# First attention layer: the output turned behind the second transposes, value steps split five and seven, and fewer waits on GpSimd

### Which function is being tuned?

```python
h = jnp.maximum(_layernorm(x, axis=-1), 0.0)
q = h.reshape(n, 8, -1).transpose(1, 0, 2) * 64 ** -0.5
k = x2.reshape(n, 8, -1).transpose(1, 0, 2)
vv = v.reshape(n, 8, -1).transpose(1, 0, 2)
scores = jnp.einsum('hnd,hmd->hnm', q, k)
scores = jnp.where(adj > 0, scores, -9e15)
attn = jax.nn.softmax(scores, axis=-1)
x = x + jnp.einsum('hnm,hmd->hnd', attn, vv).transpose(1, 0, 2).reshape(n, -1)
```

### Which lines change?

GpSimd's ten instructions for a pair of groups (three copies, two maxima, two negated maxima, three copies) no longer each wait for the one before; there is one wait behind each kind, and the last three copies release ScalarE directly, each by one count. TensorE turns the output of the unit before last in round 2, behind the second transposes, and not in round 3; five flipped value steps follow it there in place of six, and seven are left for round 3 in place of six. ScalarE copies the output right behind the first exponential of the unit, one exponential and one mask edge earlier.

```diff
--- before.py
+++ after.py
@@ -378,7 +378,7 @@
         t_ps = ctx.enter_context(nc.psum_tensor("b_t_ps", [P, G8 * P], F32))
         o_ps = ctx.enter_context(nc.psum_tensor("b_o_ps", [P, 2, 512], F32))
         s = {n: sem("b_" + n) for n in (
-            "scores", "masked", "top", "max", "exp", "flipped", "turned", "evac", "pv", "o_copied", "den", "o_turned",
+            "scores", "masked", "brought", "top", "least", "max", "exp", "flipped", "turned", "evac", "pv", "o_copied", "den", "o_turned",
             "sums", "added", "conv", "edges", "far", "passed_sp", "passed_pe", "passed_dve", "passed_pool")}
         q_in = [sem(f"b_q_in{i}") for i in range(2)]
         key_in = [sem(f"b_key_in{i}") for i in range(2)]
@@ -581,28 +581,25 @@
                     return
                 cols = slice(2 * r, 2 * r + 2)
                 part = lambda i: slice(32 * i, 32 * i + 32)
-                n = [10 * r]
-
-                def link(ins):
-                    n[0] += 1
-                    ins.then_inc(s["top"], 1)
-                    pool.wait_ge(s["top"], u.at(40, n[0]))
-                    pool.sem_inc(s["passed_pool"], 1)
-
                 pool.wait_ge(s["masked"], u.at(G8, 2 * r + 2))
                 pool.sem_inc(s["passed_pool"], 1)
                 for i in range(1, 4):
-                    link(nc.gpsimd.tensor_copy(top[:, i], mx[part(i), u.j, cols]))
+                    nc.gpsimd.tensor_copy(top[:, i], mx[part(i), u.j, cols]).then_inc(s["brought"], 1)
+                pool.wait_ge(s["brought"], u.at(12, 3 * r + 3))
+                pool.sem_inc(s["passed_pool"], 1)
                 for c in range(2):
-                    link(nc.gpsimd.tensor_scalar(top[:, 0, c:c + 1], top[:, 1, c:c + 1], top[:, 2, c:c + 1],
-                                                 top[:, 3, c:c + 1], ALU.max, ALU.max))
+                    nc.gpsimd.tensor_scalar(top[:, 0, c:c + 1], top[:, 1, c:c + 1], top[:, 2, c:c + 1],
+                                            top[:, 3, c:c + 1], ALU.max, ALU.max).then_inc(s["top"], 1)
+                pool.wait_ge(s["top"], u.at(8, 2 * r + 2))
+                pool.sem_inc(s["passed_pool"], 1)
                 for c in range(2):
                     g = 2 * r + c
-                    link(nc.gpsimd.tensor_scalar(nm[part(0), u.j, g:g + 1], top[:, 0, c:c + 1], mx[part(0), u.j, g:g + 1],
-                                                 -1.0, ALU.max, ALU.mult))
+                    nc.gpsimd.tensor_scalar(nm[part(0), u.j, g:g + 1], top[:, 0, c:c + 1], mx[part(0), u.j, g:g + 1],
+                                            -1.0, ALU.max, ALU.mult).then_inc(s["least"], 1)
+                pool.wait_ge(s["least"], u.at(8, 2 * r + 2))
+                pool.sem_inc(s["passed_pool"], 1)
                 for i in range(1, 4):
-                    link(nc.gpsimd.tensor_copy(nm[part(i), u.j, cols], nm[part(0), u.j, cols]))
-                pool.sem_inc(s["max"], 1)
+                    nc.gpsimd.tensor_copy(nm[part(i), u.j, cols], nm[part(0), u.j, cols]).then_inc(s["max"], 1)
 
             def body(u):
                 for r in range(4):
@@ -706,11 +703,11 @@
                         total(u, -1)
                     if r == 2:
                         turn(u, -1, 1)
-                        for n in range(FLIP_STEPS // 2):
+                        turn_out(u, -2)
+                        for n in range(FLIP_STEPS // 2 - 1):
                             weigh(u, -1, n)
                     if r == 3:
-                        turn_out(u, -2)
-                        for n in range(FLIP_STEPS // 2, FLIP_STEPS):
+                        for n in range(FLIP_STEPS // 2 - 1, FLIP_STEPS):
                             weigh(u, -1, n)
 
             walk(pe, body, 2)
@@ -790,7 +787,7 @@
                 if not u.exists(du):
                     return
                 sl = (u.j + du) % 2
-                act.wait_ge(s["max"], u.at(4, 4 * du + g // 2 + 1))
+                act.wait_ge(s["max"], u.at(12, 12 * du + 3 * (g // 2) + 3))
                 nc.scalar.activation(z[:, sl, g, :], z[:, sl, g, :], ACT.Exp, bias=nm[:, sl, g:g + 1],
                                      accum_out=rs[:, sl, g:g + 1]).then_inc(s["exp"], 1)
 
@@ -833,9 +830,9 @@
                 exp(u, -1, 7)
                 copy_out(u, 0)
                 exp(u, 0, 0)
+                copy_o(u)
                 exp(u, 0, 1)
                 edges(u, 0)
-                copy_o(u)
                 far(u, 0)
                 exp(u, 0, 2)
                 copy_out(u, 1)
```

### Where does the old version spend its time?

The page is one execution under the profiler, slowest core; times in us unless marked ns, Lnnn a source line. Parts: engine busy times, 40 slices in busy tenths (PEclk is TensorE's granted clock), DMA queues, the critical chain, the costliest instruction groups (busy, mean ns, idle before and its releaser), DMA issues. The chain is left out here.

```text
span 4825.1 us, 140754 instructions
## 1 busy us (share of the span) xinstructions
PE 4659.0 (97%) x46341; PEld 2741.9 (57%) x46594; DVE 4565.7 (95%) x5242; ACT 3876.2 (80%) x6406; POOL 1220.8 (25%) x5135
## 2 busy tenths in 40 slices
PE   6999999999999999999897999999999999999999
PEld 3444444444444444444444666666666666666666
DVE  8999999999999999999788999999999999999998
ACT  5888866666666666666526999999999999999999
POOL 2555555555555555555300000000000000000000
PEclk8999999999999999999998999999999999999999
DMA  8555543323433234233332111322124111242120
GB/s 333 177 178 184 186 118 73 79 65 81 106 67 86 65 87 100 65 80 73 89 119 112 72 66 59 139 76 78 59 77 138 67 70 59 78 137 78 59 77 26
DMA packets 257486, 474.81 MB, mean 98 GB/s; under 512 B 52064, under 2 KB 150880, under 8 KB 232848
## 3 DMA queue, kind: packets, MB, share of 16 engines
q1 hardware_dynamic: 257424, 474.07, 32.6%
HBM read 406.42 MB, written 67.57 MB: 98 GB/s over the span
## 5 line engine op out<-in xcount | busy, mean ns | idle before, releaser
L794 ACT ACTIVATE b_z<-b_z,b_nm 128x1024 f32<-128x1024 f32 x1024 | 1168.1, 1141 | 551.4 <-POOLq L605 545.2
L745 DVE CUSTOM_DVE_ANT_0 b_z<-b_s_ps,mask 128x1024 f32<-128x1024 f32 x1024 | 1206.1, 1214 | 149.3 <-PE b_s_ps L628 147.7
L1147 ACT ACTIVATE d_z<-d_z,d_mx 128x1024 f32<-128x1024 f32 x1024 | 1174.7, 1147 | 36.5 <-DVE d_mx L1100 22.1
L1180 ACT ACTIVATE d_pt<-d_t_ps 128x1024 f32<-128x1024 f32 x1024 | 1042.1, 1018 | 31.5 <-PE d_t_ps L1017 31.5
L1017 PE MATMUL d_t_ps<-ident,d_z 128*128 128x128 f32 x8192 | 1035.2, 277 | 9.1 <-ACT d_z L1147 7.0
L628 PE MATMUL b_s_ps<-b_k,b_q 64*32 64x512 f32 x16384 | 1005.8, 598 | 13.5 <-DMA b_q<-queries 7.7
L1017 PEld LDWEIGHTS d_t_ps<-ident,d_z 128*128 128x128 f32 x8192 | 884.9, 141 | 215.6 <-issue 174.2
L1033 PE MATMUL d_o_ps<-d_pt,v 128*64 128x256 f32 x8192 | 997.5, 385 | 0.6 <-ACT d_pt L1180 0.6
L757 DVE STREAM_TRANSPOSE b_z<-b_z 128x1536 f32<-128x1536 f32 x512 | 908.5, 1774 | 5.1 <-ACT b_z L794 5.1
L1082 DVE SCALAR_TENSOR_TENSOR d_z<-d_f_low,f,d_f_bc 128x3072 f32<-128x3072 f32 x256 | 874.2, 3415 | 2.2 <-DMA d_f_low<-f 2.2
L1100 DVE CUSTOM_DVE_ANT_0 d_z<-d_z,mask,d_mx 128x3072 f32<-128x3072 f32 x256 | 873.5, 3412 | 0.2 <-DVE d_z L1082 0.2
(11 more groups left out here) (92 smaller groups left out, 3055.1 us busy)
## 6 DMA issues: line engine op xcount, KB each, us to landing
mask<-masks SPq DMA_DIRECT2D x128, 1024.0 KB, 6.7
mask<-masks SPq DMA_DIRECT2D x384, 256.0 KB, 6.8
b_adj<-in_adj SPq DMA_DIRECT2D x32, 2048.0 KB, 9.5
masks<-mask SPq DMA_DIRECT2D x128, 256.0 KB, 4.2
b_q<-queries SPq DMA_DIRECT2D x256, 64.0 KB, 2.6
d_f_bc<-f SPq DMA_DIRECT2D x8, 2048.0 KB, 6.9
d_f_low<-f SPq DMA_DIRECT2D x8, 1536.0 KB, 10.8
b_k<-in_keys SPq DMA_DIRECT2D x8, 1024.0 KB, 5.8
```

Of the source, the lines that this page charges most:

```text
L745: nc.vector.tensor_tensor_reduce(out=z[:, sl, g, :], in0=s_ps[:, bank:bank + 2, :].rearrange("p b n -> p (b n)"), in1=mask[:, slot, g, :], ...
L794: nc.scalar.activation(z[:, sl, g, :], z[:, sl, g, :], ACT.Exp, bias=nm[:, sl, g:g + 1], accum_out=rs[:, sl, g:g + 1]).then_inc(s["exp"], 1)
L1147: nc.scalar.activation(zc, zc, ACT.Exp, bias=mx[:, v8, 1:2], scale=-1.0, accum_out=rs[:, v8, e:e + 1]).then_inc(s["exp"], 1)
L1180: nc.scalar.activation(pt[:, b % PT - 1:b % PT + 1, :], t_ps[:, b % 4 - 1:b % 4 + 1, :], ACT.Copy).then_inc(s["evac"], 1)
```

### How long did it take before?

| | |
|---|---|
| time, median of three runs | 4822.25 us (4820.35 to 4823.34) |
| the profiled execution | 4827.19 us, span 4825.1 us |
| busy over the span | TensorE 4659.0 us (97%), VectorE 4565.7 us (95%), ScalarE 3876.2 us (80%), GpSimd 1220.8 us (25%) |
| exponential of a group (L794), mean, and the readout of its sum | 1.14 us, 0.19 us |
| copy of eight transposes out of PSUM (L803), mean | 1.01 us |
| copy of a unit's output (L811) | 0.36 us |
| masking of a group (L745), flip of two groups (L757), mean | 1.21 us, 1.77 us |
| one unit in the steady stretch (first transposes at 1002.03 us, those of the next unit at 1019.78 us) | 17.75 us |
| in that unit, start of the first transposes to start of the first value steps | 4.09 us |
| granted TensorE clock | 1.00 of full speed in all stretches of the first layer read here |

### What was expected?

The prediction took TensorE to bound the first layer, losing one wait for the exponentials, with the second layer untouched. It summed 4822 - 8 (steady stretch) - 20 (mask stretch) = 4794 us, range 4782 to 4814 us.

### Faster or slower?

Faster: a run takes 0.92% less time than it did.

With the change the kernel takes 4777.43 us (median of four runs, 4775.4 to 4779.31), against 4821.64 us for the kernel before on the same chip: a ratio of 0.9908, 95% interval 0.9893 to 0.9923, or 44.2 us.

A forecast was written before the change was run, and what follows sets the result against it.

The forecast's parts named there:

- What bounds the first layer: TensorE: First layer: TensorE sets the pace, busy 198.84 of 200 us in the steady stretch, 190.74 where masks are made.
- one wait: First transposes of a unit wait for its last two exponentials: 27.3 us in the early stretch, 7.3 us later.
- The shorter GpSimd chain, forecast at 28 us: GpSimd, first layer: dropping six of ten waits per pair of groups saves 20 us in the mask stretch, 8 us after.
- at least 1.0 us earlier: GpSimd's maxima: a chain of about 4 us loses at least 1.0 us, at 0.17 us per dropped wait.
- 20 us had been forecast: Mask stretch: 20 us of TensorE's 27.3 us of waiting goes, using up nearly all of VectorE's 28.1 us of idle.
- not 8: Steady first layer, 1550 us: nearly all of the 7.3 us of waiting per 1400 us goes, 8 us.
- removes no matmul, so TensorE's work stays: TensorE: turning the output elsewhere and splitting six-six into five-seven leaves its work unchanged, no gain counted.
- The split of the value steps: TensorE's value steps: five-seven in place of six-six removes no matmul, so no gain counted.
- The fear of a late copy of the output: ScalarE's copied output arrives late behind an exponential: 0.2 us in each of 128 units, old waits unhealed, 4848 us; slower: 0.06.
- Its terms: After the first transposes: ScalarE's copy 1.0, exponential 1.3, small copy 0.36 us, against about 4.1 us of TensorE's work.

### Why was the prediction right in direction and too small?

**What bounds the first layer: TensorE, so the prediction; half right.** It added that TensorE loses one wait, that of a unit's first transposes for the last exponentials. This wait, 27.3 us in the early, mask-making stretch, is gone: from the start of the scores ahead of these transposes to their start it was 2.82 us, and is now 1.88 us, which is the length of this step without a wait. But before the change TensorE's work did not set the pace there: with 0.20 us of it taken out of every unit and GpSimd's chain left long, a mask-making unit still took 18.62 us. The loop through VectorE, GpSimd and ScalarE set it. In the rest of the layer half of the 0.20 us was lost in the same way.

**The shorter GpSimd chain, forecast at 28 us: right in sum.** With this part alone the kernel gained 27.5 us (4798.9 against 4826.4 us). The maxima were to come at least 1.0 us earlier from six dropped waits of 0.17 us. The chain of a pair of groups went from 3.99 to 3.11 us, 0.88 us, as three copies without waits take 0.64 us and not 0.54; another 0.13 us came from the direct release of ScalarE, which the prediction had not counted. A unit of the mask-making stretch went from 18.62 to 17.94 us, 22 us over 32 units, where 20 us had been forecast. In the rest of the layer it gave 5 us, not 8: the exponentials' wait of 0.17 us per unit went, but VectorE's masking then held back the scores ahead of the second transposes by 0.15 us, of which only 0.04 us had shown before. The two waits had hidden each other. That the sum came out so near is in part luck: 2 us too little in one stretch and 3 us too much in the other.

**The failed step: "removes no matmul, so TensorE's work stays", counted as zero.** The two matmuls that turn the output have weights of 128x128, like the transposes, while the scores have 64x32 and the value steps 128x64. Where they stood, between scores and value steps, they took 0.59 us; right behind the transposes they add 0.39 us. With the full change but the turning behind the five value steps of the same round, the kernel took 4798.5 us, the same as with the shorter GpSimd chain alone, against 4777.1 us with the turning at the transposes: 21 us for the neighbour. With the turning taken apart into two lone groups it took 4814.9 us. No matmul was added or taken away in any of these; what changed is how often TensorE goes from weights of one form to another. A change more costs 0.14 to 0.20 us here. The Trainium skill, TensorEngine Tiling (Array Packing), section Key Properties, states that changing the tiling mode drains TensorE. The traces agree that a change of form costs time; whether it is a drain they do not show.

**The split of the value steps, also counted as zero.** It moves no work of TensorE's either, but it decides when VectorE gets its scores. With the turning at the transposes, but six and six value steps in place of five and seven, the kernel took 4795.1 us, 18 us more: VectorE then waits 1.03 us at one place in the steady unit and is late at the next, in place of 0.60 and 0.42 us at two. So the 21 us are not the neighbour's alone: with the short chain the neighbour without the split is worth 4 us, the split without the neighbour nothing, and both together 21 us.

**The main cause of the measured gain** is the shorter GpSimd chain, which alone gives 27.5 us. The rest, 17 to 23 us, is the new order on TensorE, and it needs the short chain: alone it gives 8.3 us (4818.1 against 4826.4 us), and both give 44.2 us in one comparison and 50.6 us in another. With the long chain, TensorE's 0.20 us per unit goes into a longer wait for the exponentials: from 2.82 to 3.01 us ahead of the first transposes in the mask-making stretch, so nothing is gained there, and half of it is lost in the rest (2.05 to 2.14 us). With the short chain the new order is worth 0.18 us in a steady unit (17.833 to 17.649 us) in place of 0.09 us.

**The fear of a late copy of the output did not come true.** The prediction feared that ScalarE's copy of the output, needed sooner now, would keep TensorE waiting, and counted zero for it, with a few tenths of a microsecond to spare. Its terms (2.7 us of ScalarE's work against 4.1 us of TensorE's) leave 1.4 us; they lack the 1.2 us from the start of the first transposes to the start of their copy. In one steady unit after the change, the output's copy ended at 1012.71 us and the turning started at 1013.24 us, so a few tenths is what is left. The turning starts 0.93 us behind the start of the second transposes in both stretches and waits for nothing.

**What could have been seen before.** The loss at the first transposes is 0.167 us per unit from start to start in the steady stretch, but the list of waits showed 7.3 us over some 78 units, 0.09 us each. The cost of a group stood in the timeline before, too: 24 entries of value steps took 2.74 us and 16 took 1.88 us until the next group, which is 0.108 us for an entry and 0.15 us beyond the entries for each group. One group less of a form of its own would have come out at about 0.15 us a unit, an estimate of 19 us over 127 units, and not at zero.

### What carries over to other kernels?

On a full TensorE, count the changes of the weights' form per iteration and put small matmuls beside others of the same form: here 0.20 us a unit, 127 times, was worth 17 to 23 us, once GpSimd no longer held the unit and the value steps were split so that VectorE did not either. On GpSimd, wait once for a group of independent small instructions and not after each; look at latency times count against the period (4 x 4.40 us in 17.9 us), not at the busy share of 25%. And before adding up gains, ask of each wait what lies beside it: a unit's loops through different engines can hide each other, in both directions.

### What did the runs show of the hardware?

- Waits inside a run of GpSimd copies of 32x2 elements cost 0.16 to 0.17 us each, as much as the copy itself (0.18 us); three copies without waits took 0.64 us, against 0.86 us (3 x 0.18 + 2 x 0.16) with them.
- A lone group of 128x128 weights between groups of other forms cost 0.14 to 0.20 us beyond its matmuls: 0.365 us for one matmul of 64 columns (two entries), 0.59 us for two, 0.39 us more for two right behind transposes. Groups of 128x64 weights say the same: 16, 20, 24 and 28 entries took 1.88, 2.31, 2.74 and 3.17 us until the next group, 0.108 us for an entry and 0.15 us beyond them. Which part of it is the wait for the last results and which the load of weights that is no longer hidden was not told apart.
- A TensorE marked busy for 1500.00 of 1500 us (700 to 2200 us after the change) still lost 0.17 us of each 17.65 us to VectorE, seen only in the step of 2.05 us where 1.88 us is the length without a wait. The Trainium skill, Perfetto Trace Analysis, section Identifying the Most-Contended Engine, says that the busy share of matmuls is not a good measure of how close a kernel is to roofline, because pipelined instructions look smaller in the trace. The trace agrees that it is no good measure, with those numbers; here it hides a loss, so it errs the other way.
